# Two row tiles of 64 partitions for q's 1x1 convolution in the first half of the image too

**Trace summary.** One profiled execution on the slowest core, in us unless ns is written; L12 is line 12 of the kernel. 1 busy time (PEld: TensorE's weight loads), 2 busy tenths in 40 slices (PEclk: granted clock), 3 DMA queues, 4 the chain that ended last, 5 costly groups with the idle time before them and its releaser, 6 DMA issues.

```text
span 306.3 us, 10200 instructions; the slowest of 8 cores (301.6 to 306.3 us)
## 1 busy us (share of the span) xinstructions
PE 293.0 (96%) x4430; PEld 197.5 (64%) x4430; DVE 208.6 (68%) x406; ACT 138.6 (45%) x254; POOL 127.8 (42%) x171
## 2 busy tenths in 40 slices
PE   8899999998999998799999999999999999999995
PEld 3499999995999874568963433335434556467784
DVE  2674558565886779592107809966999798798475
ACT  1066238675667654393342045200875400474841
POOL 2085507877453683390001052000900375593462
PEclk9999999999999999989999999999999999999999
DMA  6999995124531058005420004610036300036633
GB/s 158 298 328 304 228 225 129 42 70 113 118 79 43 4 155 207 5 4 119 97 50 0 2 0 97 158 31 2 2 71 138 76 2 3 0 77 177 174 139 139
DMA packets 11212, 31.11 MB, mean 102 GB/s; under 512 B 1856, under 2 KB 3392, under 8 KB 10592
## 3 DMA queue, kind: packets, MB, share of 16 engines
q1 hardware_dynamic: 11120, 30.34, 38.2%
q0 software_dynamic: 48, 0.13, 0.1%
HBM read 12.99 MB, written 2.10 MB: 49 GB/s over the span
## 4 chain that ended last, share of the span: by engine, by line
PE 84%; DMA 5%; DVE 4%; issue 2%; ACT 2%; SPq 1%; POOL 1%; POOLq 0%; ACTq 0%
PE ps L874 27%; PE ps L783 10%; PE ps L913 8%; PE ps L889 7%; DMA arena<-q_toeplitz 3%; PE ps L863 3%; PE ps L731 3%; PE ps L799 2%; PE ps L671 2%; PE ps L1041 2%; PE ps L720 2%; PE ps L752 2%; PE ps L899 2%; PE ps L807 2%; PE ps L696 2%
## 5 line engine op out<-in xcount | busy, mean ns | idle before, releaser
L874 PE MATMUL ps<-arena 128*32 128x512 f32 (+3 forms) x840 | 84.5, 557 | 0.2
L874 PEld LDWEIGHTS ps<-arena 128*32 128x32 f32 x840 | 35.8, 108 | 46.6 <-issue 43.8
L783 PE MATMUL ps<-arena,tk 128*64 128x64 f32 x512 | 33.2, 223 | 0.2 <-issue 0.2
L783 PE MATMUL ps<-arena,tv 128*64 128x64 f32 x512 | 33.2, 223 | 0.0
L783 PEld LDWEIGHTS ps<-arena,tk 128*64 128x64 f32 x512 | 31.4, 138 | 1.3 <-issue 0.7
L783 PEld LDWEIGHTS ps<-arena,tv 128*64 128x64 f32 x512 | 31.4, 138 | 1.2 <-issue 1.1
L1189 ACT ACTIVATE arena<-ps 64x512 f32<-64x512 f32 (+1 forms) x40 | 23.5, 589 | 17.0 <-PE ps L783 16.4
L634 PE MATMUL ps<-tk 128*128 128x512 f32 (+1 forms) x42 | 23.5, 701 | 1.5 <-DVE tk L1533 1.5
L1817 POOL TENSOR_TENSOR small<-small,const 128x1 f32<-128x1 f32 x4 | 2.2, 561 | 51.2 <-DVE small L1428 51.2
L1143 ACT ACTIVATE arena<-xs,small 128x512 f32<-128x512 f32 (+2 forms) x18 | 12.1, 756 | 21.9 <-DVE small L1432 21.9
L1960 POOL TENSOR_TENSOR xs<-xs,arena 128x256 f32<-128x256 f32 x16 | 12.3, 792 | 23.0 <-DVE xs L1718 23.0
(11 more groups left out here) (184 smaller groups left out, 600.3 us busy)
## 6 DMA issues: line engine op xcount, KB each, us to landing
arena<-arena SPq DMA_DIRECT2D x32, 132.0 KB, 2.4
arena<-arena SPq DMA_DIRECT2D x16, 196.0 KB, 3.1
arena<-arena SPq DMA_DIRECT2D x10, 288.0 KB, 7.4
arena<-arena SPq DMA_DIRECT2D x10, 287.0 KB, 9.0
arena<-k_toeplitz SPq DMA_DIRECT2D x1, 2048.0 KB, 16.4
tv<-v_table SPq DMA_DIRECT2D x2, 1024.0 KB, 22.5
xs<-x_rows SPq DMA_DIRECT2D x8, 256.0 KB, 3.8
arena<-arena SPq DMA_DIRECT2D x16, 119.0 KB, 2.3
```

What stands on the lines that cost most here:

```text
L783: last = nc.tensor.matmul(ps[NF * v:NF * (v + 1), b, c:BANK:NCH], t[:, h, ch0 + c, :], kvt[:, slot_pair(half, cc, h), odd, v, ch0 - CC * c ...
L874: last = nc.tensor.matmul(ps[C * r:C * (r + 1), n if bank is None else bank, W * q.start:W * q.stop], w[:, r, dx, :], buf[:, q0 + q.start: ...
```

**Old kernel.**

| | before |
|---|---|
| executions timed, us | 307.9, 351.46, 304.38 (median 307.9) |
| the profiled execution's own time, us | 308.18 |
| its span on the slowest core, us | 306.3 (other cores from 301.6) |
| TensorE (PE) busy | 293.0 us, 96% |
| weight loads (PEld) busy | 197.5 us |
| VectorE (DVE) busy | 208.6 us |
| ScalarE (ACT) busy | 138.6 us |
| GpSimd (POOL) busy | 127.8 us |
| PE's share of the chain of waits | 84% |
| line 731 (q, first half) in that chain | 3% |
| line 696 (q, second half) in that chain | 2% |
| granted clock of the cores | 0.994 to 1.0 |

**Reference program.**

```python
x = x + L0(_gn(x), ...)      # then L1, L2, L3 in the same way

def L0(x, q_w, q_dw, kv_w, kv_dw, ...):
    q = conv2d(conv2d(x, q_w, 0), q_dw, 1, groups=c)        # 1x1, then depthwise 3x3
    kv = conv2d(conv2d(x, kv_w, 0), kv_dw, 3, groups=2 * c) # 1x1, then depthwise 7x7
    k, v = kv[:, :c], kv[:, c:]
    of = fft2(patchify(q, 8)) * fft2(patchify(k, 8))
    out = unpatchify(ifft2(of).real)
    ...                       # normalize over channels, times v, 1x1 convolution
```

**Modification.** In the first half of the image the q jobs are now listed by parity of the patch column, row of patches and row tile, as in the second half, and `q_jobs` does two of them at once: for each of 8 patches one matmul on partitions 0 to 63 into one bank and one on partitions 64 to 127 into the next, with the two 64x64 diagonal blocks of `wq`. The single matmul on 128 partitions with 128 moving columns (line 731) and its ScalarE copy (line 1162) are gone. Before the first four jobs the waits on the table banks (`tq_ev`, `tq_swap`) move into `q_jobs`, which waits for both of its banks. ScalarE waits for both jobs of a pair before it copies the first.

```diff
--- before.py
+++ after.py
@@ -71,8 +71,6 @@
         kv = []
     if cc == 1:
         return kv
-    if half == 0:
-        return kv + [(Q, row, wg) for wg in range(NQP // NWP) for row in range(2)]
     return kv + [(Q, row, (par, a)) for par in range(2) for row in range(2) for a in range(2)]
 
 
@@ -685,7 +683,10 @@
 
                 (half, _), (_, row, (par, _)) = JOBS[first]
                 for n in (first, first + 1):
-                    if jobs_in_bank(JOB_BANK[n], n):
+                    if half == 0 and n < len(TABLE_BANKS):
+                        pe.wait_ge(tq_ev, n + 1)
+                        pe.wait_ge(tq_swap, n + 1)
+                    elif jobs_in_bank(JOB_BANK[n], n):
                         pe.wait_ge(win_ev, jobs_in_bank(JOB_BANK[n], n))
                 pe.wait_ge(qs_edge, half + 1)
                 y0 = PATCH * patch_row(half, row)
@@ -702,15 +703,12 @@
 
 
                 (half, cc), (kind, i, group) = JOBS[n]
-                if kind == Q and half == 1:
+                if kind == Q:
                     if group[1] == 0:
                         q_jobs(n)
                     return
                 bank = ps[:, JOB_BANK[n], :]
-                if half == 0 and n < len(TABLE_BANKS):
-                    pe.wait_ge(tq_ev, n + 1)
-                    pe.wait_ge(tq_swap, n + 1)
-                elif jobs_in_bank(JOB_BANK[n], n):
+                if jobs_in_bank(JOB_BANK[n], n):
                     pe.wait_ge(win_ev, jobs_in_bank(JOB_BANK[n], n))
                 if kind == KV:
                     if cc == 0 and group == 0:
@@ -723,13 +721,6 @@
                     for at, piece in enumerate(sorted(i)):
                         last = nc.tensor.matmul(bank[:, P * at:P * (at + 1)], xn_flat[:, piece, P * NM:P * (NM + 1)], wkv[:, cc],
                                                 start=True, stop=True)
-                else:
-                    pe.wait_ge(qs_edge, half + 1)
-                    y0 = PATCH * patch_row(half, i)
-                    for m in range(WJ):
-                        j = 2 * (WJ * (group % 2) + m) + group // 2
-                        last = nc.tensor.matmul(bank[0:MQ].rearrange("p (c j a g) -> p a c j g", j=WJ, a=2, g=BLK // 2)[:, :, :, m, :],
-                                                qs[:, j, y0:y0 + WINQ, :].rearrange("p y x -> p (y x)"), wq, start=True, stop=True)
                 last.then_inc(win_full, 1)
 
             def windows(first, end):
@@ -1145,7 +1136,7 @@
             def window_job(n):
                 (half, cc), (kind, i, group) = JOBS[n]
                 bank = ps[:, JOB_BANK[n], :]
-                act.wait_ge(win_full, n + 2 - group[1] if kind == Q and half == 1 else n + 1)
+                act.wait_ge(win_full, n + 2 - group[1] if kind == Q else n + 1)
                 if kind == KV:
                     last = nc.scalar.activation(kvt[:, slot(i, cc), 0, :, :, NWP * group:NWP * (group + 1)],
                                                 bank.rearrange("p (v c n) -> p v c n", v=2, c=CC), ACT.Copy)
@@ -1153,14 +1144,11 @@
                     for at, piece in enumerate(sorted(i)):
                         last = nc.scalar.activation(kvt[:, slot(piece, cc), 0, :, :, NEO:],
                                                     bank[:, P * at:P * (at + 1)].rearrange("p (v c n) -> p v c n", v=2, c=CC), ACT.Copy)
-                elif half == 1:
+                else:
                     par, a = group
                     to = qt[0:MQ, :, i, NEO * par:NEO * (par + 1)].rearrange("p c (m g) -> p c m g", g=BLK)
                     last = nc.scalar.activation(to[:, :, :, BLK // 2 * a:BLK // 2 * (a + 1)],
                                                 bank[0:MQ].rearrange("p (c m g) -> p c m g", c=C, g=BLK // 2), ACT.Copy)
-                else:
-                    last = nc.scalar.activation(qt[0:MQ, :, i, NWP * group:NWP * (group + 1)],
-                                                bank[0:MQ].rearrange("p (c n) -> p c n", c=C), ACT.Copy)
                 last.then_inc(win_ev, 1)
 
             def windows(first, end):
```

**Predicted.** TensorE was taken to bound the kernel where the change acts: 7.7 us of q runs removed and 6.1 us of pairs added leave 1.6 us less on the chain, giving 306.4 us, with a range of 303.4 to 309.2 us.

**After the run.** Change in run time: +0.52%.

| | before | changed |
|---|---|---|
| median, us | 305.85 | 307.57 |
| executions | 20 | 20 |
| lowest, us | 304.24 | 305.01 |
| ratio to before, 95% interval | | 1.0052, 1.0033 to 1.0071 |

The changed kernel is slower by half a per cent, about 1.6 us, the amount by which it was forecast to be faster. In a second set of executions, on another occasion, the ratio was 1.0104 (1.0065 to 1.0143). Executions over 1.5% above the fastest of their kernel in the same set, most of them slowed as a whole (up to 351 us), are left out of all ratios and of all counts of cores.

The account below looks back on a forecast made before the run.

Parts of the forecast that it names:

- TensorE is the bound and the new pairs cost what the second half's cost: First-half q jobs on TensorE's chain: four runs totalling 7.7 us removed, pairs of the second half's shapes totalling 6.1 us added.
- VectorE's and ScalarE's copies still fit: k and v turns: VectorE's 1.29 us fits behind 1.56 us; ScalarE's 2.4 us fits in about 3.5 us.
- The value tables land in time: Tables issued at 9.3 and 10.0 us land by 35.5 us; the patch convolutions would start at 39.4 us.
- So nothing here becomes a new wait: From the k and v turns to the patch convolutions, copies and table loads hold nothing up; nearly all 1.6 us arrives.
- Less a little where ScalarE bounds the pace later: Later in the kernel, ScalarE sets the pace and takes back a little of the 1.6 us; no size given.
- is mostly the spread between executions: Whole kernel: the range of 303.4 to 309.2 us comes mostly from differences between executions.
- The strongest way to the other side: Row tiles not overlapping beside table loads: pair takes twice 1.92 us, four add 7.7 us, 315.6 us; over 2% slower: 0.02.

**Why the prediction was wrong.**

The forecast was 306.4 us, 1.6 us faster than 307.9 us, with 303.4 to 309.2 us. The median of 307.57 us lies in the range, but the kernel is slower by a ratio of 1.0052 (1.0033 to 1.0071) where it was forecast faster.

**Main cause.** TensorE reaches a fixed place of its instruction stream before the next 16 KB of its instructions have been loaded, as these come over DMA engines that are full of data until about 43 us. It then stands still, above all in the second patch convolution, and behind three of the four longest stops its clock is at 1.2 GHz for a stretch. On one profiled execution of the changed kernel the stop was 1.9 to 4.1 us on five of eight cores (on another, one of the fastest, 0.4 to 1.6 us on five, and 1.05 and 1.87 us at the next such place on two); the slowest core, with 4.08 us and the half clock, took 306.3 us, and a core with no stop 299.7 us. As the metric is the slowest core, one such core is enough: 21 of 24 executions of the changed kernel had a core at 304.5 us or more, against 8 of 30 before. With three pairs of data copies moved out of that stretch the changed kernel has no stop there on any core of its profile, and takes 0.9964 (0.9936 to 0.9992) of the time before; the same move without the change gives 1.001. Added up over the eight cores of one profile, from 15 to 62 us, such stops make 5.6 us before, 11.2 and 20.5 us in the two profiles of the changed kernel, and 5.9 us with the copies moved.

Point by point:

- *TensorE is the bound and the new pairs cost what the second half's cost, 6.1 us for 7.7 us.* Right in kind, undersized: on a core without a stop they took 5.68 us, and 2.0 us were saved on the chain up to the k tables. On seven of eight cores of the profile with the long stops, 0.23 to 1.61 us of that went again to a stop within the third pair, of the same kind.
- *VectorE's and ScalarE's copies still fit.* Right: VectorE's 1.29 us copy ended at 28.17 us, TensorE went on at 28.22 us.
- *The value tables land in time.* Right: by 33.5 us at the latest, for use at 39.2 us.
- *"So nothing here becomes a new wait."* This is the step that failed: a wait for instructions of 0.2 to 4.1 us came, on five to seven cores of a profile, and the slowest core became 1.9 us slower. The list of what TensorE waits for held semaphores alone. It left out its own instructions, though the profile before had the sign of it: on core 6 of that profile TensorE stood for 1.84 us, in the third patch convolution, "issue" in the chain; and the DMA engines' share was 0.99 to 1.06 from 15 to 41 us. The two lines from the chain of core 6 of the kernel before:

```profile
45.58 0.34 PE ps L783 x10
45.93 1.84 issue
```

Core 5, whose rows were read, stood for 0.22 us at 50.0 us, and for 1.66 us outside the rows, again until 1.3 us after the end of a 16 KB packet:

```profile
125.01 1.66 issue
126.66 0.44 PE ps L863 x5
```

From 128.9 us its granted clock was 0.50. It was the slowest core of that profile, 306.3 us where the others took 301.6 to 304.5 us. So a stop for instructions had made a slow core in the kernel before too, at another place.

- *What the change does to that wait.* Two things, of about the same size. The pairs bring TensorE there 2.0 us earlier in time. And they are 32 more matmuls (64 more records), so that the 16 KB boundary falls earlier in the work: after 28 records of the second patch convolution, where it was after 10 of the third. That is 0.34 + 0.47 + 1.05 = 1.9 us of work earlier. So the instructions are needed at 42.2 us in place of 45.9 us. The packet came earlier too, but on many cores by less: over the eight cores it started at 42.6 to 45.1 us before, and at 38.3 to 43.7 us in the profile of the changed kernel with the long stops. With a matmul of 0.6 us, whose result isn't used, put before each pair, the stop was 0.62 us on one core and none on seven, and the ratio 0.9997 (0.9976 to 1.0018).
- *"Less a little where ScalarE bounds the pace later."* It took nothing more than before: behind the later q jobs, at 69 to 75 us, TensorE waits 1.3 us for ScalarE on every core of both kernels.
- *The range "is mostly the spread between executions".* The spread of the slowest of eight cores was taken as fixed. It is where the loss came in: the median core went from 302.5 to 301.8 us, the slowest from 303.9 to 305.8 us.
- *The strongest way to the other side*, row tiles that don't overlap, at 315.6 us: didn't happen.

The Trainium skill, page "Runtime: NRT & Kernel Launch", section "Instruction fetch mechanics", states that instructions come in 16 KiB blocks of 256 over a DMA queue of the sequencer's own, and that the cost of crossing a block is "mostly hidden". The packets' 16 KB and the places of the stops agree: in one profile TensorE stops at its 469th and 596th matmul records, 127 apart, each with a weight load beside it, so 254 instructions without those that wait for semaphores. That it is hidden doesn't hold in this stretch, where the crossing cost up to 4.1 us; the measurement decides.

What stays open: why the packet is late on some cores and not on others of one execution (38.3 to 43.7 us in one profile), and how much of the loss each of the two shifts, in time and in instructions, would make alone. That the clock falls because of the stop was not tried by itself. It was seen behind the stop on three cores of one profile, while a core with a stop of 2.71 us kept its full clock; and on two cores of other profiles it fell behind the 1.3 us wait for ScalarE at 69 to 75 us, which all cores have. With the copies moved, 14 of 56 cores still have a mean granted clock of 0.994 or less, against 63 of 192; but they end at 301.9 us in the median, where those of the changed kernel end at 304.9 us.

**What to carry to other kernels.**

In this kernel a matmul that became two smaller ones saved time only once the instruction stream could follow: where the DMA engines are full, look for "issue" pieces in the middle of a loop on every core, at the same record, and compare with the packets of the instruction queue. Room for them is made by moving data transfers that aren't needed yet, and only then did TensorE's saving arrive here. With several cores and the slowest as the metric, compare the cores of many executions; one profile of each kernel pointed the wrong way here.

**What the runs showed of the hardware.**

- The pairs on two row tiles took 1.38 us behind three of four turns of k and v windows and 1.56 us between patch convolutions, with the same shapes; with a filler matmul ahead they took 1.56 us again.
- TensorE started again 1.2 to 1.6 us after the end of the 16 KB instruction packet that it stood for, in all 33 stops over 0.2 us up to 62 us in the profiles of before, of the changed kernel (two) and of the kernel with a matmul put before each pair; the packet itself took 0.9 to 2.0 us.
- A stretch at 1.2 GHz behind a stop cost 1.55 us on a core (31.16 us against 29.61 us for the same work), beside another with an equal stop of 2.71 us at full clock.
